# TensorE's part of the second layer written out step by step instead of in a loop

### Which function is being tuned?

```python
x = layernorm(x + L0(x, adj, ...))        # top-1 expert, batch norm, relu
# second layer, per graph, 16 heads of 32
q, k, v = heads(x @ Wq.T), heads(x @ Wk.T), heads(x @ Wv.T)
a = einsum('bhnd,bhmd->bhnm', q, k) * 512 ** -0.5 + 2 * adj
p = softmax(a)                            # rows that are all zero give 0
o = merge(einsum('bhnm,bhmd->bhnd', p, v)) @ Wo.T
x = layernorm(x + o)
```

### What does the change do?

The helper that lays out the pipeline takes the first step of the loop as an argument too, and TensorE passes the same number for its first and last, so that its loop is empty and all 33 steps are written out with constant values in their waits. The other four engines keep their loops.

```diff
-            def pipeline(eng, body, loop_to=NQ - 1):
+            def pipeline(eng, body, loop_to=NQ - 1, loop_from=3):
 
 
                 def step(s):
                     body(*(s + n if s.i is not None or 0 <= s.k + n < NQ else None for n in (1, 0, -1, -2)))
-                steps(eng, step, -1, 3, loop_to, NQ + 1, 4)
+                steps(eng, step, -1, loop_from, loop_to, NQ + 1, 4)
...
-                    pipeline(pe, body)
+                    pipeline(pe, body, NQ - 1, NQ - 1)
```

### What did one profiled run look like?

How to read it: one execution, slowest core, us unless ns; L and a number is a source line. 1 busy time by engine, 2 the same in 40 slices (tenths; PEclk the granted TensorE clock), 3 DMA queues, 4 the chain that set the end, 5 groups by cost and what they waited for, 6 DMA issues and landing times. The chain is left out here.

```text
span 1445.4 us, 31277 instructions
## 1 busy us (share of the span) xinstructions
PE 1308.0 (90%) x9862; PEld 1092.2 (76%) x9863; DVE 981.7 (68%) x1679; ACT 700.0 (48%) x1519; POOL 634.8 (44%) x496
## 2 busy tenths in 40 slices
PE   6769999939999999999999899989998999999995
PEld 6758888728877777777777787878777877777783
DVE  3455555464777777777777777777777777777765
ACT  3436666634544554544444444445544455454441
POOL 0004444456545444444444555555554444444411
PEclk9989999978999999999999999999999999999996
DMA  8934344451111111111111111111111111111100
GB/s 249 298 93 95 87 93 88 91 176 58 39 47 46 54 47 48 46 46 62 59 49 54 49 46 46 47 47 46 47 46 48 49 51 46 48 46 48 45 17 30
DMA packets 69542, 98.58 MB, mean 68 GB/s; under 512 B 24128, under 2 KB 24128, under 8 KB 69440
## 3 DMA queue, kind: packets, MB, share of 16 engines
q1 hardware_dynamic: 69440, 97.04, 22.2%
HBM read 62.94 MB, written 34.08 MB: 67 GB/s over the span
## 5 line engine op out<-in xcount | busy, mean ns | idle before, releaser
L873 POOL TENSOR_TENSOR big<-big 64x512 f32<-64x512 f32 x248 | 348.7, 1406 | 92.8 <-issue 38.5
L941 ACT ACTIVATE big<-big 128x1024 f32<-128x1024 f32 x64 | 67.9, 1060 | 303.5 <-POOL big L854 303.2
L924 ACT ACTIVATE big<-ps 32x256 f32<-32x256 f32 x512 | 191.4, 374 | 36.9 <-PE ps L1139 30.8
L1139 PE MATMUL ps<-xTh,w_h 128*128 128x256 f32 x1024 | 171.0, 289 | 1.8 <-DVE xTl L1018 1.4
L1139 PE MATMUL ps<-xTl,w_h 128*128 128x256 f32 x1024 | 162.0, 280 | 0.0
L1139 PE MATMUL ps<-xTh,w_l 128*128 128x256 f32 x1024 | 161.8, 280 | 0.0
L899 POOL TENSOR_TENSOR big<-big,minus_half 128x2 f32<-128x2 f32 x32 | 22.4, 701 | 315.0 <-DVE big L1006 315.0
L1139 PEld LDWEIGHTS ps<-xTh,w_h 128*128 128x128 f32 x1024 | 138.5, 189 | 16.4 <-issue 11.9
L1168 PE MATMUL ps<-big 128*64 128x256 f32 x1024 | 126.7, 390 | 13.8 <-issue 13.5
L1139 PEld LDWEIGHTS ps<-xTl,w_h 128*128 128x128 f32 x1024 | 138.6, 189 | 0.0
L1139 PEld LDWEIGHTS ps<-xTh,w_l 128*128 128x128 f32 x1024 | 138.5, 188 | 0.0
(11 more groups left out here) (148 smaller groups left out, 2625.6 us busy)
## 6 DMA issues: line engine op xcount, KB each, us to landing
big<-in_x SPq DMA_DIRECT2D x64, 512.0 KB, 5.3
z_scratch<-zs SPq DMA_DIRECT2D x132, 128.0 KB, 2.2
big<-z_scratch SPq DMA_DIRECT2D x32, 512.0 KB, 4.2
out<-big SPq DMA_DIRECT2D x64, 256.0 KB, 2.1
z_sums<-in_expert_w SPq DMA_DIRECT2D x16, 256.0 KB, 4.3
zs<-in_adjT SPq DMA_DIRECT2D x32, 64.0 KB, 4.1
big<-in_adj SPq DMA_DIRECT2D x32, 64.0 KB, 2.0
big<-in_wqT SPq DMA_DIRECT2D x1, 1024.0 KB, 5.6
```

The lines of the kernel that those rows point to most:

```text
L873: nc.gpsimd.tensor_tensor(zt, zt, tab[rows, k, ds(e[g], 1), :].rearrange("p a d -> p (a d)"), op).then_inc(bn_applied, 1)
L924: ins = nc.scalar.activation(kz[b.slot(2)][rows, c_, :, j * N:(j + 1) * N], ring(RING_K[c_])[rows, 0:2 * P].rearrange("p (g n) -> p g n", ...
L941: nc.scalar.activation(sc[:, t, :, :], sc[:, t, :, :], ACT.Exp).then_inc(exp_done, 1)
L1139: ins = pe.matmul(dst, lhs(c_), rhs(c_), start=(n == 0), stop=(n == 3 * C - 1))
```

### How long did it take before?

| what | value |
|---|---|
| median of three runs | 1448.05 us (1445.08 to 1452.47) |
| the profiled execution | 1447.2 us, span 1445.4 us |
| TensorE matmuls | busy 1308.0 us, 90% of the span |
| TensorE weight loads | busy 1092.2 us, 76% |
| VectorE | busy 981.7 us, 68% |
| ScalarE | busy 700.0 us, 48% |
| GpSimd | busy 634.8 us, 44% |
| granted TensorE clock, mean | 0.974 of full speed |

### What did the forecast say?

The prediction took a ring through all engines to set the 34.03 us step. Turn ends (2.5 us, part of which may stay) and clock falls (2 us) gave 4 us off 1448: 1444 us, range 1439 to 1449.

### Did it help?

The edit hardly moved the run time (-0.43%).

With TensorE's second layer written out the kernel takes 1443.91 us (median of 13 runs, 1441.04 to 1446.12) against 1449.88 us of the kernel before, measured beside it (13 runs, 1445.08 to 1453.55). The ratio is 0.9957 with a 95% interval of 0.9943 to 0.9971: 6.0 us, 0.4%. The two profiled executions differ by less, 1443.2 us of span against 1445.4, because the second layer's first transposes started 2.7 us later in the one of after (328.48 against 325.80 us), behind a part in which nothing was changed.

The account below looks back on a forecast made before the run.

Parts of the forecast that it names:

- the clock's term: First scores behind the loop's pauses: one or two falls of TensorE's clock that would not come without the pause, 2 us.
- the ring that sets the step: Second layer: output projection, VectorE, GpSimd's batch norm and shift, exponential, scaled probabilities, TensorE's transposes; sets the 34.03 us step.
- A turn's end costs 0.42 us, six times, 2.5 us: TensorE's loop: a turn of four steps takes 136.54 us against 136.12, so its end costs 0.42 us, not 2.2.
- The longer program is fetched without a stall: TensorE's instruction queue: 24 more steps of some 430 instructions are read ahead in straight order, with no stall.
- as many bytes: TensorE's instruction queue: as many bytes as before, 1.41 MB, since the loop's code seems fetched anew each turn.

### Why was the prediction right?

**The main cause.** The loop's taken branch back makes TensorE stand still for 2.0 to 3.1 us, six times. What the change saves is what follows from this branch: mainly half-speed matmuls, because TensorE's clock falls now and then, and in the smaller part plain lateness. In three profiled executions of the kernel before, six turns of the loop (four steps each) took 823.00, 828.77 and 823.33 us, on average 6.5 us more than the same 24 steps of the straight program, 818.57; the medians differ by 6.0 us. Eleven of these 18 turns have no fall of the clock and took 136.81 us on average against 136.43: 0.38 us of lateness a turn, 2.3 us for six. The other 4.2 us or so are in the turns with falls.

**The time.** It was predicted at 1444 us, within 0.5%, and measured at 1443.91 us, ratio 0.9957 (0.9943 to 0.9971). That the time agrees to 0.1 us is luck: the prediction took 4 us off 1448.05 us, and measured beside the straight program the kernel before took 1449.88, so the change was worth 6.0 us. The missing 2 us are in the clock's term.

**The pause lies outside the ring that sets the step: right.** The prediction said that TensorE's pauses at the turns' ends, 13.5 us in all, cost little because a wait of 1.9 us for VectorE follows in the same step. After the change the pauses are gone and that wait has grown from 54.6 to 65.8 us in all. With a pause of 2.0 us put into 27 steps of the straight program the steps stayed at 34.04 us.

**A turn's end costs 0.42 us, six times, 2.5 us: about right in size.** The prediction took the turn over four regular steps (136.12 us) as the cost, from one turn, and said that part of it may belong to the other engines' loops. Part does stay: with TensorE's loop gone a turn still takes 136.43 us, 0.31 over those steps. But the turns of the kernel before differ. The four without a fall in the first profile took 136.56 us on average, 0.13 over 136.43, and the seven in the two others 136.71 to 137.41. Over all eleven, 0.38 us a turn go with TensorE's branch.

**The clock behind the pauses, 2 us: too small.** The term stood for one or two falls that would not come without the pause, and it is the larger part. Three profiled executions had 2, 5 and 2 falls in the steps (one of the last two behind the sixth turn), and the turns with falls took 137.94 to 140.36 us. With the lateness of the other turns taken off, this leaves about 4.2 us for each execution. The executions that were not profiled say the same more strongly. Over 48 undisturbed ones of the kernel before, on two chips, the span follows the mean granted clock: 1442.0 us at 0.976 and 1.4 us more for each 0.001 less (straight line, scatter 1.4 us; 1441.8 and 1442.8 us at 0.976 for the chips by themselves). The straight program's 13 executions average 1442.0 us at 0.976. At the same clock the two kernels are equally fast within about 1 us, which leaves less for lateness than the 2.3 us of the turns; the exact split stays open. The Trainium skill has in "TensorE: Matmul & The Clock Gate", section "What's actually happening", that the engine runs at 1.2 GHz after idleness and at 2.4 GHz when kept busy. The scores at 3.53 us in place of 1.95, 1.8 times as long, agree with those two levels.

That idleness can do this, and lateness not, was shown with larger doses. With pauses of 2.8 us in 27 steps the kernel took 1492.60 us, and 15 of the 27 pauses had half-speed scores behind them. With 3.0 us of TensorE's own work in the same places, which makes the scores later still, it took 1462.91 us and had no fall of the clock in these steps at all. With pauses of 2.0 us the effect was not seen: in 27 steps they gave a ratio of 0.9994 (0.9963 to 1.0024) and as much work 0.9984 (0.9958 to 1.001).

**Register values.** With a loop of one turn, every wait still on a register but no branch back, the kernel took 1445.21 us, ratio 0.9956 (0.994 to 0.9973), and six turns took 818.85 us. So the taken branch is the cause of the difference, and the arithmetic of the waits has no part that shows.

**The longer program is fetched without a stall: right; as many bytes: wrong.** There is no "issue" wait in the straight program's steps. It moves fewer instruction bytes, 1.15 MB in 70 packets against 1.41 MB in 86, and so does the loop of one turn. The kernel before holds its looped steps only once in the program and still moves 16 packets more, so the loop's code is fetched anew in every turn, as the prediction read it, and the six branches back add packets to that. TensorE stands still at each of them for 2.0 to 3.1 us. The Trainium skill has in "Runtime: NRT & Kernel Launch", section "Instruction fetch mechanics", that code is read ahead in straight order only, and that a taken branch to a place outside what is held stalls until that is fetched. The trace agrees, with six idle times on "issue" and 16 packets that are both gone where no branch is taken.

**What stays open.** What decides behind which pause the clock falls. At the turns' ends of the kernel before it fell behind pauses of 2.17 to 2.90 us, five times, and not behind 13 others of 2.02 to 3.06 us. Six pauses of 2.0 us in the straight program gave 0.9981 (0.9955 to 1.0007) and six times as much work 0.9987 (0.9962 to 1.0012), which tells nothing apart, and the straight program itself was not timed beside them, so it isn't known whether either gave back a part of the gain. Only five of the nine falls seen in the kernel before stood right behind a turn's end. The other four came behind ordinary waits of 1.85 to 1.95 us, of which four profiles without the branch have 100 and no fall. That the turn's end brings on these later falls too, perhaps because it shifts the waits in time, is suggested by this and was not tested.

### What carries over to other kernels?

A pause that the profile shows on an engine is worth what the step gets longer by, not its own length: compare whole turns with and without it, and with the loop of the other engines still there, before giving it a price. Then look at what it does to TensorE's clock: a pause that is hidden in slack can still cost more in half-speed matmuls behind it than by its lateness (34 us against 14 with the 27 pauses of 2.8 us). And take the price from more than one profile, since one execution had turns 0.13 us late on average and another 0.56. Where TensorE's loop can be written out, or made a single turn, the branch back goes away at no cost that showed here.

### What did the runs show of the hardware?

- TensorE's clock fell behind idle times of 1.85 to 2.9 us inside a stretch that is 94% busy, and a turn with one fall took 1.5 to 2.4 us more than the straight program's (137.94 to 138.78 against 136.43 us).
- Falls come in series: with pauses of 2.8 us in each step, eight first scores in a row, from 839.75 to 1096.04 us, were slow, while three in a row, from 524.50 to 593.88 us, had been at full speed behind equal pauses.
- The time of the kernel before scatters by 20 us between executions on one chip (spans of 1438.7 to 1459.0 us), and nearly all of it goes with the granted clock (0.978 to 0.965). Not all of this is in the pipeline's steps: of 12.6 us between two profiles half lay in the first 480 us.
- A wait that compares with a register cost TensorE nothing measurable, and a taken branch back of its loop 2.0 to 3.1 us of idle time (18 seen).
